# Band attention and ternary feed-forward on eight cores: load order, weight space, shorter lags, heads contiguous, VectorE's pairs apart

**Trace summary.** How to read it: one execution, slowest core, us unless ns; L and a number is a source line. 1 busy time by engine, 2 the same in 40 slices (tenths; PEclk the granted TensorE clock), 3 DMA queues, 4 the chain that set the end, 5 groups by cost and what they waited for, 6 DMA issues and landing times.

```text
span 213.9 us, 4494 instructions; the slowest of 8 cores (211.6 to 213.9 us)
## 1 busy us (share of the span) xinstructions
PE 139.3 (65%) x1395; PEld 82.2 (38%) x1410; DVE 143.2 (67%) x229; ACT 124.0 (58%) x134; POOL 103.6 (48%) x161
## 2 busy tenths in 40 slices
PE   0012560016271563767699899899998999999982
PEld 0011210011220251544456556555655566666440
DVE  2143540092718769985989999998989979666722
ACT  0443500082547578476868769779687687776430
POOL 5151000142123520447668577596584676865670
PEclk9999999999999995899999999999999999999999
DMA  5999999546627161276666577799775544852234
GB/s 173 250 331 305 277 294 298 145 84 198 138 65 179 39 168 41 49 168 163 166 139 236 170 233 282 130 250 283 116 284 173 142 106 147 203 171 101 98 129 169
DMA packets 14248, 37.93 MB, mean 177 GB/s; under 512 B 2096, under 2 KB 4144, under 8 KB 13712
## 3 DMA queue, kind: packets, MB, share of 16 engines
q1 hardware_dynamic: 13072, 31.41, 52.1%
q10 hardware_dynamic: 1152, 6.23, 10.6%
HBM read 21.56 MB, written 12.01 MB: 157 GB/s over the span
## 4 chain that ended last, share of the span: by engine, by line
DVE 28%; PE 23%; DMA 18%; issue 13%; ACT 7%; POOLq 3%; POOL 3%; SPq 1%; ACTq 1%; DVEq 1%
PE ps_ff L583 11%; DMA alphab<-alpha 8%; DMA wlf<-wl 7%; PE ps_wp L528 6%; DVE xs L338 5%; DMA xs<-x 3%; DVE st L342 3%; DVE st L331 3%; DVE sums L364 3%; PE ps_bt L542 3%; DVE st L332 3%; DVE st L343 3%; DVE mx L352 3%; ACT wtern L501 2%; DVE wtern L414 2%
## 5 line engine op out<-in xcount | busy, mean ns | idle before, releaser
L583 PE MATMUL ps_ff<-wtern,xn2T 128*128 128x512 bf16 x241 | 56.9, 379 | 1.5 <-issue 0.7
L528 PE MATMUL ps_wp<-wlb,xnT 128*128 128x496 bf16 x128 | 39.0, 461 | 23.7 <-ACT xnT L438 23.7
L431 ACT ACTIVATE xn<-xs,nm,rs 128x1024 bf16<-128x1024 f32 x16 | 19.9, 1242 | 33.8 <-POOL nm L269 33.8
L453 ACT COPY bts<-ps_bt 128x1024 bf16<-128x1024 bf16 x32 | 30.6, 1006 | 14.3 <-PE ps_bt L542 14.3
L299 POOL TENSOR_TENSOR xs<-xs,biasb 128x1024 f32<-128x1024 f32 x16 | 37.8, 2363 | 0.0
L583 PEld LDWEIGHTS ps_ff<-wtern,xn2T 128*128 128x128 bf16 x256 | 23.5, 98 | 23.8 <-issue 0.6
L516 PE MATMUL ps_t<-ident,xn 128*128 128x128 bf16 x128 | 11.9, 248 | 29.7 <-ACT xn L431 29.2
L528 PEld LDWEIGHTS ps_wp<-wlb,xnT 128*128 128x128 bf16 x128 | 14.0, 113 | 43.4 <-issue 34.5
L373 DVE TENSOR_TENSOR xs<-ps_ff,xs 128x512 f32<-128x512 f32 x32 | 22.1, 691 | 12.3 <-PE ps_ff L583 9.2
L265 POOL TENSOR_SCALAR ve<-mv 128x1 f32<-128x1 f32 (+1 forms) x17 | 4.1, 239 | 49.9 <-DVE mv L334 29.3
L289 POOL TENSOR_TENSOR wn<-ex,recs 128x496 bf16<-128x496 f32 x16 | 19.8, 1237 | 8.0 <-DVE recs L368 8.0
(11 more groups left out here) (45 smaller groups left out, 207.6 us busy)
## 6 DMA issues: line engine op xcount, KB each, us to landing
xs<-x SPq DMA_DIRECT2D x16, 512.0 KB, 5.9
out<-xs SPq DMA_DIRECT2D x16, 512.0 KB, 5.0
bn<-stage SPq DMA_DIRECT2D x32, 192.0 KB, 4.2
xs<-wt ACTq DMA_DIRECT2D x4, 1024.0 KB, 25.9
xhs<-xn SPq DMA_DIRECT2D x31, 128.0 KB, 3.8
wlf<-wl ACTq DMA_DIRECT2D x4, 496.0 KB, 10.7
stage<-wn SPq DMA_DIRECT2D x16, 124.0 KB, 2.1
stage<-zero SPq DMA_DIRECT2D x1, 1548.0 KB, 36.4
```

The lines of the kernel that those rows point to most:

```text
L431: scalar.activation(slot(xn, i, NX1, C), xs_t(i), ACT.Identity, bias=nm1[:, i + 1:i + 2], scale=rs1[:, i + 1:i + 2]).then_inc(s_n1, 1)
L453: scalar.copy(bts[:, o:o + 1024], ps_bt[g][:]).then_inc(s_ge, 1)
L528: mm = tensor.matmul(ps_wp[:, 0:F], xnT[:, o + cc * 128:o + (cc + 1) * 128], wlb[:, cc * F:(cc + 1) * F], start=(cc == 0), stop=(cc == NC8 ...
L583: mm = tensor.matmul(ps_ff[hf][:], xn2T[:, o + cc * 128:o + (cc + 1) * 128], wtern[:, cc * C + 512 * hf:cc * C + 512 * hf + 512], start=(c ...
```

**Timings so far.**

- time, median of 3 runs: 215.05 us (214.75 to 215.73)
- the profiled execution: its time, its span: 215.48 us, 213.9 us
- spans of the eight cores: 211.6 to 213.9 us
- busy: TensorE, VectorE, ScalarE, GpSimd: 139.3, 143.2, 124.0, 103.6 us
- chain that ended last, by engine: VectorE 28%, TensorE 23%, DMA 18%, issue 13%, ScalarE 7%
- zero fill of the staging area: 1548 KB, 36.4 us from issue to landing
- alpha; bias (broadcast): 16.6 us; 512 KB, 17.1 us to landing
- first weights (4 loads); feed-forward weights (4 loads): 496 KB, 10.7 us each; 1024 KB, 25.9 us each
- staging write; band read (median): 2.1 us; 4.2 us

**Reference program.**

```python
def layernorm(x): return (x - mean(x)) / sqrt(var(x) + 1e-5)     # over the 1024 channels
def attn(y, w_lin):            # y: 4 x 4096 x 1024, w_lin: (16*31) x 1024
    w = softmax(einsum('btc,fc->btf', y, w_lin).reshape(B, T, 16, 31), axis=-1)
    # out[t, head] = sum over k of w[t, head, k] * y[t - 30 + k, head], heads of 64 channels
def ffn(y, weight, alpha, bias):
    delta = 0.7 * mean(abs(weight))
    wt = where(weight > delta, 1, where(weight < -delta, -1, 0)) * alpha
    return einsum('bsd,od->bso', y, wt) + bias
x = x + attn(layernorm(x), w_lin)
x = x + ffn(layernorm(x), weight, alpha, bias)
```

**Patch.**

- Alpha is loaded first. Tile 0 of x goes out at once, tiles 1 and 2 once the third quarter of the first weights has landed; the bias goes out in round 3; ScalarE issues the feed-forward weights after its casts.
- The f32 feed-forward weights get a tensor of their own (`wtf`), and x loads wait for nothing. For the space: staging slots 3 to 2, buffers of xn 7 to 6, of bn 4 to 3, of xn2T 4 to 3.
- Aggregate, second norm and feed-forward run 3, 5 and 6 rounds behind the projection instead of 4, 6 and 7.
- The logits are ordered by head, 31 taps contiguous; the product on GpSimd writes them back tap by tap. Only the parts of the staging area outside the weights are zeroed.
- VectorE's dependent pairs have another instruction between them. The sum of absolute values runs in rounds 2 and 3 (VectorE) and 3 and 4 (ScalarE), its total in round 4, all ternary weights in round 5. GpSimd's product comes ahead of the second norm's scales.

```diff
 BREAD = 32 * H
-NSTG = 3
...
-LB = 4
+NSTG = 2
...
+LB = 3
 LX = LB + 1
...
-NX1 = 7
-NBN = 4
-NXT2 = 4
+NX1 = 6
+NBN = 3
+NXT2 = 3
 XAHEAD = 3
...
     out_d = nc.dram_tensor("out", [T, C], F32, kind="ExternalOutput")
-    stage_d = nc.dram_tensor("stage", [NSTG * 128 * SROW], BF16, kind="Internal")
+    stage_d = nc.dram_tensor("stage", [NSTG * 128 * SROW + BOFF], BF16, kind="Internal")
...
     wn = al("wn", [128, 2 * F], BF16)
-    zero = al("zero", [128, SROW // 2], BF16)
+    zero = al("zero", [128, SROW - F], BF16)
+    wtf = al("wtf", [128, NC8 * C], F32)
     bn = al("bn", [128, NBN * BROW], BF16)
...
-    def wtf(q, n=1):
-        return xs[:, (8 + q) * C:(8 + q + n) * C]
     def slot(t, i, n, size):
...
     def _(sync):
+        sync.dma_start(alphab[:], bass.AP(alpha_d, 0, [[0, 128], [1, 1]])).then_inc(s_al_ld, 16)
         sync.dma_start(xh[32:64, :], halo_d[:]).then_inc(s_halo, 16)
...
-        for i in range(XAHEAD):
+        load_x(0)
+        sync.wait_ge(s_wl[2], 16)
+        for i in range(1, XAHEAD):
             load_x(i)
         sync.wait_ge(s_zb, 1)
-        sync.dma_start(bass.AP(stage_d, 0, [[NSTG * SROW, 128], [SROW // 2, 2 * NSTG], [1, SROW // 2]]),
-                       bass.AP(zero, 0, [[SROW // 2, 128], [0, 2 * NSTG], [1, SROW // 2]])).then_inc(s_zd, 16)
+        sync.dma_start(bass.AP(stage_d, BOFF + F, [[NSTG * SROW, 128], [SROW, NSTG], [1, SROW - F]]),
+                       bass.AP(zero, 0, [[SROW - F, 128], [0, NSTG], [1, SROW - F]])).then_inc(s_zd, 16)
+        sync.dma_start(bass.AP(stage_d, 0, [[BOFF, 1], [1, BOFF]]), zero[0:1, 0:BOFF]).then_inc(s_zd, 16)
...
             if i == 0:
-                sync.wait_ge(s_zd, 16)
+                sync.wait_ge(s_zd, 32)
             if i >= NSTG:
...
                 half_shift(n + 1)
-            if n == 0:
+            if n == 3:
                 sync.dma_start(biasb[:], bass.AP(bias_d, 0, [[0, 128], [1, C]])).then_inc(s_ba_ld, 16)
-                sync.dma_start(alphab[:], bass.AP(alpha_d, 0, [[0, 128], [1, 1]])).then_inc(s_al_ld, 16)
             if 0 <= n - 1 < NT:
...
             if n + XAHEAD < NT:
-                if n + XAHEAD == 8:
-                    sync.wait_ge(s_tern, NC8)
                 load_x(n + XAHEAD)
...
             gpsimd.tensor_tensor(
-                bass.AP(wn, o, [[2 * F, 128], [H, K], [1, H]]),
-                bass.AP(ex, o, [[2 * F, 128], [H, K], [1, H]]),
-                bass.AP(recs, i * H, [[NT * H, 128], [0, K], [1, H]]),
+                bass.AP(wn, o, [[2 * F, 128], [1, H], [H, K]]),
+                bass.AP(ex, o, [[2 * F, 128], [K, H], [1, K]]),
+                bass.AP(recs, i * H, [[NT * H, 128], [1, H], [0, K]]),
                 ALU.mult).then_inc(s_mu, 1)
...
                 gpsimd.wait_ge(s_al_ld, 16)
+            if 0 <= n - 1 < NT:
+                weights_mul(n - 1)
             if 0 <= n - LX < NT:
                 ln2(n - LX)
-            if 0 <= n - 1 < NT:
-                weights_mul(n - 1)
             if 0 <= n - L2 < NT:
...
     def _(vector):
-        def stats1(k):
+        def stats1_in(k):
+            if k == 0:
+                return slice(32, 64), xh[32:64, 0:512], xh[32:64, 512:C]
+            return slice(0, 128), xs_t(k - 1, 0, 512), xs_t(k - 1, 512, 512)
+        def stats1_a(k):
             if k == 0:
                 vector.wait_ge(s_halo, 16)
-                p, a, b = slice(32, 64), xh[32:64, 0:512], xh[32:64, 512:C]
             else:
                 vector.wait_ge(s_x[k - 1], 16)
-                p, a, b = slice(0, 128), xs_t(k - 1, 0, 512), xs_t(k - 1, 512, 512)
+            p, a, _ = stats1_in(k)
             vector.bn_stats(st1[p, 12 * k:12 * k + 6], a)
+        def stats1_b(k):
+            p, _, b = stats1_in(k)
             vector.bn_stats(st1[p, 12 * k + 6:12 * k + 12], b).then_inc(s_st, 1)
+        def aggr1(k):
+            p = stats1_in(k)[0]
             vector.wait_ge(s_st, k + 1)
...
             vector.bn_stats(st2[:, 12 * i + 6:12 * i + 12], xs_t(i, 512, 512)).then_inc(s_st2, 1)
+        def aggr2(i):
             vector.wait_ge(s_st2, i + 1)
...
             vector.wait_ge(s_wp, i + 1)
-            m = mx[:, i * H:(i + 1) * H]
-            by_head = bass.AP(ps_wp, 0, [[512, 128], [1, H], [H, K]])
-            vector.tensor_reduce(m.unsqueeze(2), by_head, AX.X, ALU.max, opt_input=False,
-                                 opt_output=False).then_inc(s_mx, 1)
+            vector.tensor_reduce(mx[:, i * H:(i + 1) * H].unsqueeze(2),
+                                 bass.AP(ps_wp, 0, [[512, 128], [K, H], [1, K]]), AX.X, ALU.max,
+                                 opt_input=False, opt_output=False).then_inc(s_mx, 1)
+        def less_max(i):
             vector.wait_ge(s_mx, i + 1)
                 vector.wait_ge(s_ex, i - 1)
-            vector.tensor_tensor(bass.AP(lg, (i % 2) * F, [[2 * F, 128], [H, K], [1, H]]),
-                                 bass.AP(ps_wp, 0, [[512, 128], [H, K], [1, H]]),
-                                 bass.AP(mx, i * H, [[NT * H, 128], [0, K], [1, H]]),
+            vector.tensor_tensor(bass.AP(lg, (i % 2) * F, [[2 * F, 128], [K, H], [1, K]]),
+                                 bass.AP(ps_wp, 0, [[512, 128], [K, H], [1, K]]),
+                                 bass.AP(mx, i * H, [[NT * H, 128], [1, H], [0, K]]),
                                  ALU.subtract).then_inc(s_sub, 1)
...
             vector.tensor_reduce(sums[:, i * H:(i + 1) * H].unsqueeze(2),
-                                 bass.AP(ex, (i % 2) * F, [[2 * F, 128], [1, H], [H, K]]), AX.X, ALU.add,
+                                 bass.AP(ex, (i % 2) * F, [[2 * F, 128], [K, H], [1, K]]), AX.X, ALU.add,
                                  opt_input=False, opt_output=False).then_inc(s_sum, 1)
+        def reciprocals(i):
             vector.wait_ge(s_sum, i + 1)
...
-        stats1(0)
-        stats1(1)
+        for k in range(2):
+            stats1_a(k)
+            stats1_b(k)
+            aggr1(k)
         for q in range(0, NC8, 2):
             vector.tensor_copy(wlb[:, q * F:(q + 1) * F], wlf[:, q * F:(q + 1) * F]).then_inc(s_cast, 1)
-        stats1(2)
+        stats1_a(2)
+        stats1_b(2)
+        aggr1(2)
         for n in range(NI):
                 residual(n - LX)
+            if 0 <= n - 1 < NT:
+                row_sums(n - 1)
+            if 0 <= n - LX < NT:
                 stats2(n - LX)
             if 0 <= n - 1 < NT:
-                row_sums(n - 1)
+                reciprocals(n - 1)
+            if 0 <= n - LX < NT:
+                aggr2(n - LX)
             if 0 <= n - LF < NT:
...
             if n + 2 < NT:
-                stats1(n + 3)
+                stats1_a(n + 3)
+            if n < NT:
+                less_max(n)
+            if n + 2 < NT:
+                stats1_b(n + 3)
             if 0 <= n - LF < NT:
                 out_half(n - LF, 1)
-            if n in (1, 2):
-                for q in range(2 * (n - 1), 2 * (n - 1) + 2):
+            if n + 2 < NT:
+                aggr1(n + 3)
+            if n in (2, 3):
+                for q in range(2 * (n - 2), 2 * (n - 2) + 2):
                     if q % 2 == 0:
                         vector.wait_ge(s_wt[q // 2], 16)
-                    vector.tensor_reduce(absp[:, q:q + 1].unsqueeze(2), wtf(q).unsqueeze(1),
-                                         AX.X, ALU.add, apply_absolute_value=True).then_inc(s_absv, 1)
-            if n == 2:
+                    vector.tensor_reduce(absp[:, q:q + 1].unsqueeze(2), wtf[:, q * C:(q + 1) * C].unsqueeze(1), AX.X,
+                                         ALU.add, apply_absolute_value=True).then_inc(s_absv, 1)
+            if n == 4:
                 vector.wait_ge(s_absv, 4)
...
                 vector.tensor_scalar(dlt[:, 0:1], ps_ff[0][:, 0:1], 0.7 / (C * C), None, ALU.mult).then_inc(s_dlt, 1)
-            if n in (3, 4):
-                for q in range(4 * (n - 3), 4 * (n - 3) + 4):
+            if n == 5:
+                for q in range(NC8):
...
                     wt_q = wtern[:, q * C:(q + 1) * C]
-                    vector.scalar_tensor_tensor(wt_q, wtf(q), dlt[:, 0:1], wt_q,
+                    vector.scalar_tensor_tensor(wt_q, wtf[:, q * C:(q + 1) * C], dlt[:, 0:1], wt_q,
                                                 ALU.is_gt, ALU.min).then_inc(s_tern, 1)
...
                              wl_d[:, 2 * q * F:2 * (q + 1) * F]).then_inc(s_wl[q], 16)
-        for q in range(4):
-            scalar.dma_start(wtf(2 * q, 2),
-                             wt_d[:, 2 * q * C:2 * (q + 1) * C]).then_inc(s_wt[q], 16)
         def norm1(i):
...
             scalar.copy(wlb[:, q * F:(q + 1) * F], wlf[:, q * F:(q + 1) * F]).then_inc(s_casta, 1)
+        for q in range(4):
+            scalar.dma_start(wtf[:, 2 * q * C:2 * (q + 1) * C],
+                             wt_d[:, 2 * q * C:2 * (q + 1) * C]).then_inc(s_wt[q], 16)
         for n in range(NI):
...
                 exps(n)
-            if n in (1, 2):
```

(14 more changed lines are left out.)

**Estimate beforehand.** Bounds in turn: the alpha load in the head, a later x load, then VectorE's 8.32 us per tile from about 100 us. 215 - 12 - 7 - 5.6 - 4 + 4 = 190 us, range 182 to 202.

**Effect.** The edit cost 0.74% of the run time.

The changed kernel takes 217.17 us (median of 20 runs, 215.50 to 219.39), the kernel before 215.41 us on the same chips: ratio 1.0074, 95% interval 1.0049 to 1.0098. Nothing is won; three quarters of a per cent are lost. The profiled execution spans 216.1 us; its cores lie between 208.0 and 216.1 us. Some executions fall into a slower state of the chip: medians are over all executions, ratios over the others only.

A forecast was written before the change was run, and what follows sets the result against it.

The forecast's parts named there:

- new waits: Band read back one round before use, two staging slots instead of three, GpSimd's product writing with a stride: 4 us added.
- The forecast's way to end slower: Shorter band lag exposes write plus read each round, 2.5 us over 8.32 in 16 rounds: 40 us, ending near 222; chance 0.03.
- Alpha ahead of the rest: In the head: alpha loaded first takes 16 us off the chain, 4 given back for later feed-forward weights: 12 us saved.
- x loads free of the ternary weights: After the head: x loads no longer wait for ternary weights to leave xs, where the chain stood 6.80 us: 7 saved.
- bunched: The ternary work stays but is bunched; no size of its own was given.
- Lags one shorter: At the draining end: one round less, 5.6 us saved.
- VectorE's dependent pairs and contiguous sums: Full rounds: about 0.1 us less between some four pairs, 0.3 less sums; 0.4 us in ten rounds, 4 saved.
- Rounds of 7.9 us: Rounds set by VectorE at 8.32 us per tile were to take 7.9 us.
- TensorE's 7.75 us: A whole round where TensorE runs without a wait, taken as the limit once VectorE is relieved.
- GpSimd's product: Its strided write was counted with the staging changes inside the 4 us added for new waits.

**Why the prediction was wrong.**

The forecast was 190 us; 217.17 us came out, a ratio of 1.0074 to the kernel before. The main cause lies in the head, the part up to the row maximum of tile 7: taking alpha out of the way and freeing the x loads were to save 19 us there, and 2.8 us were saved (3.8 on the mean core). The waits were for bytes and moved to other loads: alpha put first alone gave 1 us, and with half of the feed-forward weights left out the changed kernel is 2.6% faster. That is 16 of the 27 us by which the forecast is off; some 3 of the 16 are the shorter lags, which cost that stretch 3.1 us when measured alone. The eight full rounds from tile 7 to tile 15 took 3.0 us more, where the forecast had some 4 us less, and the end took 1.0 us more on the slowest core, where it had 5.6 less.

That the kernel became slower at all comes from costs of its own, each measured alone. GpSimd's product doubled (with the old order of the logits the changed kernel takes 1.65% less). VectorE's subtraction waits behind an x load (the two swapped back: 1.6% less). Lags 3, 5 and 6 make the kernel before 2.0% slower. Together that is some 5%, 11 us, where the forecast had 4 us for new waits. They were measured on two kernels, and that they add up was not tried; if they do, some 9 us are left for all gains. The freed x loads, the smaller zero fill, the later bias, the fewer slots and buffers, and the pairs set apart were not measured alone.

The forecast's way to end slower, 222 us, does not come out of its own terms: 190 + 40 is 230 us, or 226 without the 4 for waits.

- **Alpha ahead of the rest, 12 us.** The forecast took the 16.55 us on the chain for the price of alpha's place in the queue. With alpha alone moved to the front of the kernel before, it took 0.9955 of its time, 1 us less; the x load that had gone out right behind alpha now stood on the chain for 20.66 us. The step that failed is taking the wait on alpha for the only one: in the trace before, VectorE stood 10.82 us for that x load, until 1.2 us after alpha had landed. In the changed kernel the DMA engines are busy without a gap from 20 to 39 us, at 343 GB/s. With 2 of the 4 MB of feed-forward weights loaded it is 2.6% faster, and the x wait falls from 6.54 to 1.49 us: bytes, not order, bind there. The DMA row of the page before (9 tenths in each slice from 5 to 37 us) said so.
- **x loads free of the ternary weights, 7 us.** The 6.80 us at 92 us did vanish, but x waits of 13.72 and 8.71 us stand earlier. Together with the term above it is worth 81.7 - 78.9 = 2.8 us from the row maximum of tile 0 to that of tile 7, where the forecast had 19; the costs of the lag and of the product in that stretch are in the 2.8. At tile 4 the changed kernel leads by 12.6 us (62.64 against 75.26 us); the ternary weights, now all in round 5, take it back (round 5 to 6 takes 18.9 us against 7.0). The forecast had only called them "bunched". That is a shift of work, not a fault of the place: with the weights worked on in the old rounds the kernel took 1.0143 of before.
- **Lags one shorter, 5.6 us.** Forecast as a round less; measured alone as 2.0% more. The step that failed is counting a round as simply gone. There is one round less in all, but ten instead of nine have both a projection and a feed-forward; the first of them is paid in the head (with the shorter lags alone, 84.8 against 81.7 us up to tile 7), and the end has to pay it back. There TensorE waits for the band read, which the kernel before never does: 2.7 to 4.3 us by core in the changed kernel. The stretch behind tile 15 takes 40.1 to 43.0 us on its cores, against 41.8 to 42.1 before: up to 1.9 us saved on some, none on the slowest. This was the mechanism that the forecast named for the other side; its price was taken as 4 us for all new waits, and its place as the full rounds, where it hardly shows (66.9 against 66.5 us for eight).
- **VectorE's dependent pairs and contiguous sums, 4 us.** The sums fell from 1.03 to 0.66 us, a little more than forecast, and VectorE's busy time by 10.6 us. Rounds of 7.9 us did not come: 8.7 us with the slow product, and with the old order of the logits 8.25 against 8.31. The step that failed is taking TensorE's 7.75 us as the next limit. The next limit is no engine but a loop over two rounds, second norm, transposes, feed-forward, aggregate, residual, statistics, GpSimd's product, scales and bias: 16.62 us for two rounds with the old product, 17.4 with the slow one; a shorter queue on VectorE touches only a piece of it. Setting the pairs apart also had a price: the statistics between maximum and subtraction wait for an x load, 1.6% of the time.
- **GpSimd's product.** The forecast named its stride and put it into 4 us with the staging. Alone the order of the logits costs 3.6 us in the changed kernel, 4.4 in the one before, where the later product also holds back the x loads. It went from 1.24 to 2.38 us; GpSimd's instructions then fill 7.18 of the 8.76 us of a round, and the product stands in the loop above as well. With the product walking tap by tap over the logits by head it takes about 1.5 us and the kernel 0.9847 of before, 2.3% less than the change.

The Trainium skill, "GPSIMD Engine Reference", section "Performance pitfalls for Q7 kernels", gives 50% more per element for reads with a step over 8 bytes. Here the strided read made the product 1.53 us against 1.24 to 1.26 (medians), 21 to 24%, and the measurement decides. The 2.38 us of the change came with the exponentials read contiguously, so they are not this cost.

The Trainium skill, "SBUF — State Buffer", section "Door 1: The DMA port swizzle", says that each access that crosses to a new line of 16 bytes pays. The trace agrees in direction on VectorE: in the kernels before and after, sums over exponentials 64 bytes apart took 0.96 to 1.03 us, over adjacent ones 0.65 to 0.66.

**What to carry to other kernels.**

Before a wait on a small transfer is booked as gain, look at what the other engines wait for at that time, and at the DMA share of that stretch: if it is full, moving one load only renames the wait. When an engine is relieved, follow the chain once around the loop of the software pipeline, over as many rounds as it takes, and take the next limit from that and not from the next busiest engine. An instruction put between two dependent ones must not wait for anything that they do not wait for; and a transfer round trip through HBM needs its lag most where the rounds are shortest, at the end. A shorter lag takes away a round at either edge and adds one in the middle. And where the slowest of eight cores is the metric, read the cores one by one: a wait that differs between them counts with its worst case.

**What the runs showed of the hardware.**

- GpSimd's product of 128 x 496 elements took 1.24 us all contiguous (the reciprocal repeated in the outer dimension), about 1.5 us with one operand read at a stride of 124 bytes, and 2.38 us with 2-byte results written 32 bytes apart and the reciprocal repeated innermost (which of the two costs it, no run parts). VectorE's subtraction kept 0.66 to 0.68 us in either order.
- VectorE's reduction of 496 elements in SBUF gained a third when the reduced elements became adjacent (0.98 to 0.66 us), its maximum over the same shape in PSUM gained nothing (0.66 to 0.67 us).
- The granted clock in the profile did not tell the pace of the matmuls in the head. Before the change it was 1.00 (the upper level, 2.4 GHz) from 39 to 57 us, and yet the eight projection matmuls of a tile took 3.48 us on the chain there, against 1.67 us at 169 us. In the changed kernel it was 0.64 on average over that stretch, between the two levels, with TensorE busy 10.42 of 18 us instead of 4.48, and the eight took 3.23 us. No run was made on this; it is open.
